# Sandwich layer on one core: the residual formed by VectorE from unnormalised attention, its shift added with the gate's norm, other norms on ScalarE

## The edit

Layer norm over the attention output is scale and shift per row. The change forms the residual as `x + att * rstd` in one VectorE instruction per tile, leaving out the shift `-mean * rstd`; a shift that is the same over a row drops out of the next layer norm, and it is added to the output together with the shift of the gate's norm (`gshift = gshift_part + ashift`). The norm of the residual, and the first norm of the sequences behind the first, go from VectorE (subtract, multiply) to ScalarE (scale and bias), with the biases made on GpSimd. The factor `top[OUT]` leaves the inverse row sums: bias and epsilon are scaled once instead. The copy of the carried column goes from GpSimd to ScalarE. Slots move by one or two, and the hand-written tails of all engines are put in another order.

```diff
@@ -60,15 +60,15 @@
     PROJECT = 33
     ATTEND = 33
     ATT_RSQRT = 34
-    ATT_NORM = 34
-    RESIDUAL = 35
-    RES_STATS = 36
-    RES_RSQRT = 39
-    MIX_IN = 39
-    MIX_HIGH = 40
-    MIX_LOW = 41
-    TURN_MIX = 42
-    DIFF = 45
+    RESIDUAL = 36
+    RES_STATS = 37
+    RES_RSQRT = 40
+    MIX_NORM = 41
+    MIX_HIGH = 41
+    MIX_LOW = 42
+    TURN_MIX = 43
+    DIFF = 46
+    CARRY = 47
     MIX = (48, 50)
     SPLIT = (49, 51)
     SPLIT_LOW = (50, 52)
...
     Q_LOW = -3
-    PREP, PREP_EVERY = 18, 12
-    PREP_LOAD, PREP_STATS, PREP_RSQRT, PREP_NORM, PREP_HIGH, PREP_LOWER, PREP_TURN = -8, 0, 1, 2, 4, 6, 7
+    PREP, PREP_EVERY = 20, 12
+    PREP_LOAD, PREP_STATS, PREP_RSQRT, PREP_NORM, PREP_HIGH, PREP_LOWER, PREP_TURN = -8, 0, 1, 2, 4, 5, 6
...
@@ -477,6 +491,13 @@
                 pool.wait_ge(row_square_made, 1)
                 pool.tensor_tensor(inv_row[:, :], row_square[:, :], minus_half[:, 0:1], ALU.pow).then_inc(inv_row_made, 1)
                 pool.wait_ge(inv_top_made, 1)
+                pool.tensor_scalar(bias_row[:, :], bias_row[:, :], inv_top[:, OUT:OUT + 1], 0.0, ALU.mult,
+                                   ALU.add).then_inc(bias_scaled, 1)
+                pool.tensor_tensor(att_part[:, :], inv_top[:, OUT:OUT + 1], inv_top[:, OUT:OUT + 1],
+                                   ALU.mult).then_inc(att_part_made, 1)
+                pool.wait_ge(att_part_made, 1)
+                for t in range(RT):
+                    pool.tensor_scalar(att_eps[:, t:t + 1], att_part[:, :], EPS, 0.0, ALU.mult, ALU.add).then_inc(att_eps_made, 1)
...
-            def att_rsqrt(h, shifts):
+            def att_rsqrt(h):
                 pool.wait_ge(a_moments, (h + 1) * RT)
+                if h == 0:
+                    pool.wait_ge(att_eps_made, RT)
                 if h >= LEFT:
-                    pool.wait_ge(att_normed, h * RT)
-                pool.tensor_tensor(avar[:, :], amv[:, :, 1], eps[:, :], ALU.add).then_inc(a_eps_added, 1)
-                if shifts > 0:
-                    pool.tensor_tensor(aminus[:, :], zeros[:, :], amv[:, :, 0], ALU.subtract).then_inc(a_mean_turned, 1)
+                    pool.wait_ge(res_made, h * RT)
+                pool.tensor_tensor(avar[:, :], amv[:, :, 1], att_eps[:, :], ALU.add).then_inc(a_eps_added, 1)
                 pool.wait_ge(a_eps_added, h + 1)
                 pool.tensor_tensor(arstd[:, :], avar[:, :], minus_half[:, 0:RT], ALU.pow).then_inc(a_rstd_made, 1)
-                if shifts > 0:
-                    pool.wait_ge(a_rstd_made, h + 1)
-                    pool.wait_ge(a_mean_turned, shifts)
-                    pool.tensor_tensor(ashift[:, :], aminus[:, :], arstd[:, :], ALU.mult).then_inc(a_shift_made, 1)
-
-            def res_rsqrt(h):
+
+            def att_shift(h):
+                pool.wait_ge(a_rstd_made, h + 1)
+                pool.tensor_tensor(aminus[:, :], zeros[:, :], amv[:, :, 0], ALU.subtract).then_inc(a_mean_turned, 1)
+                if h >= 4:
+                    pool.wait_ge(out_made, (h - 3) * RT)
+                pool.wait_ge(a_mean_turned, h + 1)
+                pool.tensor_tensor(ashift[:, h % 4, :], aminus[:, :], arstd[:, :], ALU.mult).then_inc(a_shift_made, 1)
+
+            def res_rsqrt(h, shifts):
                 pool.wait_ge(r_moments, (h + 1) * RT)
                 if h == 0:
                     pool.wait_ge(scales_made, 3 + RT)
-                if h >= LEFT:
+                if h >= 1:
                     pool.wait_ge(mix_in_made, h * RT)
                 pool.tensor_scalar(rvar[:, :], rmv[:, :, 1], EPS, mix_shrink[:, 1:2], ALU.add, ALU.mult).then_inc(r_eps_added, 1)
+                if shifts > 0:
+                    pool.tensor_tensor(rminus[:, :], zeros[:, :], rmv[:, :, 0], ALU.subtract).then_inc(r_mean_turned, 1)
                 pool.wait_ge(r_eps_added, h + 1)
                 pool.tensor_tensor(rrstd[:, :], rvar[:, :], minus_half[:, 0:RT], ALU.pow).then_inc(r_rstd_made, 1)
+                if shifts > 0:
+                    pool.wait_ge(r_rstd_made, h + 1)
+                    pool.wait_ge(r_mean_turned, shifts)
+                    pool.tensor_tensor(rshift[:, :], rminus[:, :], rrstd[:, :], ALU.mult).then_inc(r_shift_made, 1)
...
                     pool.wait_ge(g_mean_turned, shifts)
-                    pool.tensor_tensor(gshift[:, :], gminus[:, :], grstd[:, :], ALU.mult).then_inc(g_shift_made, 1)
-
-            def add_attention(h):
-                if h >= LEFT:
-                    pool.wait_ge(res_made, h * RT)
-                pool.wait_ge(res_in[h % 2], (h // 2 + 1) * 16)
-                if h >= 4:
-                    pool.wait_ge(out_made, (h - 3) * RT)
-                for t in range(RT):
-                    pool.wait_ge(att_normed, h * RT + t + 1)
-                    pool.tensor_tensor(res[:, h % 4, t, :], x_res[:, h % 2, t, :], att[:, h % 2, t, :],
-                                       ALU.add).then_inc(res_made, 1)
+                    pool.tensor_tensor(gshift_part[:, :], gminus[:, :], grstd[:, :], ALU.mult).then_inc(g_part_made, 1)
+                    pool.wait_ge(g_part_made, shifts)
+                    pool.wait_ge(a_shift_made, h + 1)
+                    pool.tensor_tensor(gshift[:, :], gshift_part[:, :], ashift[:, h % 4, :], ALU.add).then_inc(g_shift_made, 1)
...
@@ -723,6 +731,14 @@
             def qk_high():
                 act.wait_ge(w_scale_made, 1)
                 act.activation(qk_hi[:, :, :], pair(QK_BANK[:, :]), ACT.Identity, scale=w_scale[:, 0:1]).then_inc(qk_hi_made, 1)
+
+            def pre_norm(n):
+                i = n % 2
+                act.wait_ge(pre_shift_made, n - NJ + 1)
+                for t in range(NT):
+                    o = rows_of(n)[:, t, :]
+                    act.activation(o, o, ACT.Identity, bias=pshift[:, i, t:t + 1],
+                                   scale=prstd[:, i, t:t + 1]).then_inc(pre_normed, 1)
 
             def planes_high(n):
...
-            def attention_norm(h, shifts):
-                act.wait_ge(a_shift_made, shifts)
-                if h >= LEFT:
-                    act.wait_ge(att_normed, h * RT)
-                for t in range(RT):
-                    act.activation(att[:, h % 2, t, :], att[:, h % 2, t, :], ACT.Identity, bias=ashift[:, t:t + 1],
-                                   scale=arstd[:, t:t + 1]).then_inc(att_normed, 1)
+            def mix_norm(h, shifts):
+                act.wait_ge(r_shift_made, shifts)
+                for t in range(RT):
+                    act.activation(att[:, h % 2, t, :], res[:, h % 4, t, :], ACT.Identity, bias=rshift[:, t:t + 1],
+                                   scale=rrstd[:, t:t + 1]).then_inc(mix_in_made, 1)
...
+
+            def carry(h):
+                act.wait_ge(xt_made, h + 1)
+                if h >= 1:
+                    act.wait_ge(mixed_made[0], h * HALVES)
+                    act.wait_ge(mixed_made[1], h * HALVES)
+                if (h + 1) % PER == 0:
+                    copy(xt[:, (h + 1) % 2, :, 0], zeros[:, :]).then_inc(carried, 1)
+                else:
+                    copy(xt[:, (h + 1) % 2, :, 0], xt[:, h % 2, :, ROWS]).then_inc(carried, 1)
...
-            mix_in_out(H - 5)
             exponents(H - 1, 1)
+            probs_high(H - 1, 0)
+            split_high(H - 6, 1)
             split_high(H - 6, 0)
-            split_high(H - 6, 1)
-            probs_high(H - 1, 0)
-            attention_norm(H - 4, H - 3)
-            split_high(H - 5, 1)
+            mix_norm(H - 5, H - 4)
             probs_high(H - 1, 1)
...
@@ -1016,14 +1049,13 @@
 
             def inverse_sums(h):
                 dve.wait_ge(exp_made, (h + 1) * RT)
-                dve.reciprocal(inv_sum[:, h % 4, :], row_sum[:, h % 4, :]).then_inc(sum_inverted, 1)
-                dve.wait_ge(sum_inverted, h + 1)
-                dve.tensor_scalar(inv_sum[:, h % 4, :], inv_sum[:, h % 4, :], top[:, OUT:OUT + 1], None,
-                                  ALU.mult).then_inc(inv_made, 1)
+                dve.reciprocal(inv_sum[:, h % 4, :], row_sum[:, h % 4, :]).then_inc(inv_made, 1)
 
...
@@ -1087,15 +1120,13 @@
                     dve.bn_aggr(gmv[:, t, :], gst[:, t, :]).then_inc(g_moments, 1)
 
             def add_attention(h):
-                if h >= LEFT:
-                    dve.wait_ge(res_made, h * RT)
+                dve.wait_ge(a_rstd_made, h + 1)
                 dve.wait_ge(res_in[h % 2], (h // 2 + 1) * 16)
                 if h >= 4:
                     dve.wait_ge(out_made, (h - 3) * RT)
                 for t in range(RT):
-                    dve.wait_ge(att_normed, h * RT + t + 1)
-                    dve.tensor_tensor(res[:, h % 4, t, :], x_res[:, h % 2, t, :], att[:, h % 2, t, :],
-                                       ALU.add).then_inc(res_made, 1)
+                    dve.scalar_tensor_tensor(out=res[:, h % 4, t, :], in0=att[:, h % 2, t, :], scalar=arstd[:, t:t + 1],
```

(215 more changed lines are left out.)

84 lines of the change are left out of this document (33 added, 51 removed).

## The computation

```python
def layernorm(x):                    # no learned weights, eps 1e-5
    return (x - mean(x)) / sqrt(var(x) + 1e-5)

# x: [4, 2048, 256] float32
def attention(x):                    # x is layernorm(x)
    q, k, v = split(x @ weight_qkv)  # first and last 64 rows of the contraction in fp16
    s = softmax(q @ k.T / sqrt(256))
    return (s @ v) @ out_w.T + out_b

def ffn(x):                          # x is layernorm(x)
    x_prev = shift_by_one_token(x)   # zero for the first token
    xr = mu_r * x + (1 - mu_r) * x_prev
    xk = mu_k * x + (1 - mu_k) * x_prev
    r = sigmoid(xr @ W_r.T)
    return r * (square(relu(xk @ W_k.T)) @ W_v.T)

x = x + layernorm(attention(layernorm(x)))
out = x + layernorm(ffn(layernorm(x)))
```

## Baseline

| | |
|---|---|
| median of 3 runs | 833.16 us (830.95 to 833.72) |
| profiled execution | 831.39 us |
| its span in the trace | 829.6 us |
| mean granted TensorE clock | 0.989 |
| busy, TensorE / VectorE | 782.6 us (94%) / 759.6 us (92%) |
| busy, ScalarE / GpSimd | 510.0 us (61%) / 479.8 us (58%) |
| chain that ended last | TensorE 61%, VectorE 32%, issue 4%, GpSimd 1% |

### Its profile

One profiled execution on the slowest core, in us unless ns is written; L12 is line 12 of the kernel. 1 busy time (PEld: TensorE's weight loads), 2 busy tenths in 40 slices (PEclk: granted clock), 3 DMA queues, 4 the chain that ended last, 5 costly groups with the idle time before them and its releaser, 6 DMA issues.

```text
span 829.6 us, 16266 instructions
## 1 busy us (share of the span) xinstructions
PE 782.6 (94%) x5765; PEld 568.3 (69%) x5765; DVE 759.6 (92%) x1822; ACT 510.0 (61%) x631; POOL 479.8 (58%) x692
## 2 busy tenths in 40 slices
PE   4879999999999998999999998999999999998983
PEld 3436677777767775777776775777777777777872
DVE  5698989999999999999999999999999999899895
ACT  3375555676666665667656666666766667665453
POOL 2210255577656566576655766656776576567674
PEclk9999999999999999999999999999999999999998
DMA  7565777587757585756676755747767465458301
GB/s 183 115 152 109 152 170 142 122 160 141 155 87 160 124 175 118 146 132 119 158 127 152 151 132 119 160 90 160 140 140 141 105 113 115 108 122 185 83 26 52
DMA packets 365090, 108.69 MB, mean 131 GB/s; under 512 B 338768, under 2 KB 364752, under 8 KB 365008
## 3 DMA queue, kind: packets, MB, share of 16 engines
q1 hardware_dynamic: 365008, 107.64, 62.4%
HBM read 18.75 MB, written 8.39 MB: 33 GB/s over the span
## 4 chain that ended last, share of the span: by engine, by line
PE 61%; DVE 32%; issue 4%; POOL 1%; DMA 1%; SPq 1%; ACT 0%; DVEq 0%; POOLq 0%
DVE p_lo L1010 7%; DVE probs L994 6%; PE S L1308 5%; PE S L1309 5%; PE S L1310 5%; PE S L1312 5%; PE S L1311 5%; PE Y L1329 4%; PE Y L1332 4%; PE Y L1330 4%; PE Y L1331 4%; PE Y L1333 4%; PE M L1276 4%; PE M L1278 4%; PE M L1277 4%
## 5 line engine op out<-in xcount | busy, mean ns | idle before, releaser
L994 DVE TENSOR_SCALAR_CACHE_REDUCE probs<-S 128x512 f32<-128x512 f32 x256 | 172.9, 676 | 18.2 <-PE S L1312 18.2
L745 ACT ACTIVATE probs<-probs,exp_bias,kappa 128x2048 f32<-128x2048 f32 x64 | 134.0, 2093 | 82.7 <-DVE exp_bias L1005 82.0
L1010 DVE TENSOR_TENSOR p_lo<-probs,p_hi 128x2048 f16<-128x2048 f32 x64 | 175.1, 2736 | 2.0 <-ACT p_hi L695 1.9
L1329 PE MATMUL Y<-pt_hi,planes 128*128 128x256 f16 x496 | 135.4, 273 | 0.0
L1330 PE MATMUL Y<-pt_lo,planes 128*128 128x256 f16 x496 | 135.3, 273 | 0.0
L1331 PE MATMUL Y<-pt_hi,planes 128*128 128x256 f16 x496 | 135.3, 273 | 0.0
L1332 PE MATMUL Y<-pt_lo,planes 128*128 128x256 f16 x496 | 135.3, 273 | 0.0
L1333 PE MATMUL Y<-pt_hi,planes 128*128 128x256 f16 x496 | 135.3, 273 | 0.0
L695 ACT ACTIVATE p_hi<-probs 128x2048 f16<-128x2048 f32 x64 | 121.4, 1897 | 18.4 <-DMA pt_lo<-p_lo 18.3
L1308 PE MATMUL S<-turned,q_hi 128*128 128x512 f16 x256 | 97.8, 382 | 15.2 <-DVE q_lo L985 12.1
L1309 PE MATMUL S<-turned,q_lo 128*128 128x512 f16 x256 | 97.8, 382 | 0.0
(11 more groups left out here) (208 smaller groups left out, 2047.9 us busy)
## 6 DMA issues: line engine op xcount, KB each, us to landing
x_res<-in_L_attn_x SPq DMA_DIRECT2D x32, 256.0 KB, 3.1
out_x<-gate SPq DMA_DIRECT2D x32, 256.0 KB, 2.2
xs<-in_L_attn_x SPq DMA_DIRECT2D x28, 128.0 KB, 3.0
xs<-in_L_attn_x SPq DMA_DIRECT2D x14, 256.0 KB, 3.4
pt_hi<-p_hi SPq DMA_TRANSPOSE x62, 4.0
pt_lo<-p_lo SPq DMA_TRANSPOSE x62, 4.0
mxt<-mx SPq DMA_TRANSPOSE x27, 3.3
pt_hi<-in_L_attn_weight_qkv SPq DMA_DIRECT2D x3, 128.0 KB, 3.1
```

What stands on the lines that cost most here:

```text
L994: dve.tensor_scalar(probs[:, h % 2, t, c * BLK:(c + 1) * BLK], S[k % RING][:, :], 1.0, None, ALU.mult, ALU.max, accum_out=chunk_max[:, t, ...
L1010: dve.tensor_tensor(p_lo[:, t, :], probs[:, h % 2, t, :], p_hi[:, t, :], ALU.subtract).then_inc(p_lo_made, 1)
L1329: pe.matmul(to[:, 0, :], low, p_h, start=first, stop=False, skip_group_check=True)
```

## Forecast, written ahead of the run

The prediction took TensorE to set the pace with VectorE close behind, VectorE leading in the last 50 us. From 833 us it took off 6 us in the middle and 3 us in the tail: 824 us, range 815 to 834.

## Timing with the edit

New time over old: 0.9849, so faster.

The changed kernel takes 820.12 us (819.43 to 820.81), the kernel before 833.02 us beside it: 12.9 us less, ratio 0.9849, 95% interval 0.9829 to 0.9870. Its profiled execution has a span of 818.7 us, against 829.6 us.

A forecast was written before the change was run, and what follows sets the result against it.

The forecast's parts named there:

- TensorE sets the pace, VectorE close behind it: Whole kernel: TensorE never idle from 600 to 700 us; in the two stretches before, VectorE 96% and 97% busy.
- The 14 us: Middle stretches of 220 and 200 us: TensorE's instructions would take 213 and 193 us at its pace, about 14 us lost.
- 6 us from the middle: Middle stretches: a lighter VectorE wins back 6 us of the 14 us TensorE loses there.
- VectorE lighter by 50 us: VectorE over the whole kernel: about 93 us removed, about 44 us added by the fused residual, net some 50 of 760.
- The removed terms: VectorE: second inverse-sums instruction 30.1 us, residual norms some 36 us, later sequences' norms 26.6 us; about 93 us in all.
- Part of the price may only move to a neighbour: VectorE: prices partly waiting for GpSimd's hold on a port or the like (two elements took 941 ns); no size given.
- 3 us from the tail: Last 50 us: VectorE leads; one tile pass fewer from attention to residual for each of the last heads saves 3 us.
- The strongest way to the other side: ScalarE's norms wait for GpSimd's shifts, delaying exponents and high parts; VectorE and TensorE starve, 0.2 us a head, 839 us; slower 0.14.

## Looking back

### Why the prediction came out right, and where its terms were off

**The main cause.** VectorE's queue was overfull in the stretches in which the next sequence is prepared: four of their eight heads carry the preparation. TensorE needs 23.70 us a head (five heads without preparation took it 118.48 us). The kernel before gave VectorE 25.27 us of work in such a head, which took 26.03 us, and TensorE waited for instructions of VectorE that came late (7.4 us of waits from 227 to 617 us; in the changed kernel none from 228 to 727 us). Some 3.5 us more were TensorE itself, busy longer on the same matmuls (191.92 and 190.74 us for 1427, against 189.59 and 189.58), in part at a lower granted clock (0.93 on the mean in one of the heads with a wait). With VectorE relieved, eight heads take 189.59 us instead of 195.39, and the next eight 189.58 instead of 194.82: 11.0 us. The opening (1.65 us more in the profiled execution) and the drain (1.5 us less) nearly cancel, and the profiled spans differ by 10.9 us. Both directions were shown. Either of two single reliefs on the kernel before gives most of the 12.9 us: the second instruction of the inverse sums gone, 11.1 us; the first norm of the later sequences moved to ScalarE, 9.5 us. In both, the sixteen heads from 8 to 24 take what they take in the changed kernel (379.7 and 379.2 us against 379.2; 390.2 before). And statistics instructions that nothing reads, added to the changed kernel, cost 2.6 us with seven a head, where a prepared head holds 22.50 us of VectorE's work, but 33 us with fourteen, where it holds 24.80; 15.4 of the 33 us are lost in these sixteen heads.

**Where the line is.** Not at the single head: with the second instruction of the inverse sums gone, a prepared head still held 24.57 us and TensorE idled for 0.15 us. Added up over the six heads from 8 to 13, for which TensorE needs 142.2 us (6 x 23.70), VectorE had 145.3 us of work before and 144.9 us with fourteen statistics a head, and TensorE idled; it had 137.3 us with the first norm moved, 135.2 us with the inverse sums relieved, 133.4 us with seven statistics and 121.0 us after the change, and TensorE did not. One run lies between: in the changed kernel with both norms and the second instruction of the inverse sums back on VectorE it was 140.9 us, and TensorE idled; there VectorE's queue also lost time by waiting for GpSimd's inverse root and for scores. Over how many heads one has to add is not settled: over all eight the kernel before had 188.6 us for TensorE's 189.6.

**TensorE sets the pace, VectorE close behind it: right.** That time was lost from 180 to 600 us, and that a lighter VectorE wins it back, is what happened: TensorE was busy 220 of 220 and 200 of 200 us there after the change. The 14 us were a little high: the 86 matmuls that it does more there are 11.4 us at its pace of 0.133 us (189.59 us for 1427).

**6 us from the middle: mis-sized, 11.0 measured.** The prediction had VectorE 96 to 97% busy over hundreds of microseconds, and from there guessed that less than half of the loss would return. That average hid two kinds of heads. As long as VectorE falls behind in a stretch of heads, work taken off it shortens them, down to TensorE's pace; from there on nothing is gained. The whole loss of the middle returned, but for 0.5 us already with two fifths of the relief (38.6 of 97 us).

**VectorE lighter by 50 us: 97 measured.** The removed terms were priced well: 93 us forecast; the three groups fell by 30.1, 37.5 and 23.8 us, 91.4 in all. The fused residual was priced at the 684 ns of the token mixing and took 484 ns, 28.3 us instead of 44. The rest was not in the sum: the token mixing fell from 82.1 to 63.1 us and the low part of the probabilities from 175.1 to 159.5 us, with the same shapes and counts.

**"Part of the price may only move to a neighbour": not on VectorE.** With the two-element instruction alone gone, VectorE's busy time fell from 759.6 to 721.0 us, 38.6 us for an instruction of 30.1: its neighbour got shorter too (the low part of the probabilities, 175.1 to 162.4 us). GpSimd, which is off the path, got longer instead: busy for 479.8 us before and 501.3 us in that kernel, with three instructions more (692 and 695); its residual adds alone rose from 44.7 to 58.9 us. The whole change takes these adds and the carried columns (39.3 us) from GpSimd, and it is still busy for 477.2 us: it makes the new biases, and its add of gate and residual rose from 46.2 to 88.0 us for the same 62 instructions.

**3 us from the tail: 1.5 measured.** Only the profiled executions show this. That VectorE's work counts there nearly in full did not come: behind head 29 it has 5.8 us less of it (78.36 to 72.57 us), and the drain is 1.5 us shorter. What of it is the new order and what the fused residual was not tried. They don't carry the result, as the two single reliefs of the kernel before bring 11.1 and 9.5 us without either. That 824 us came within 4 us of the measured 820.1 is in part luck: 5 us too little for the middle, 1.5 us too much for the tail, and 1.65 us in the opening that were not in the sum.

**The strongest way to the other side: it did not come.** The norms on ScalarE were to wait for GpSimd's shifts and hold back the exponents. ScalarE's wait for the shift of its norm behind the attention was 58.1 us before; after, the norm of the residual in its list waits 20.3 us for its shift and the norm of the later sequences 11.1 us, in an engine busy for 67% of the span, and TensorE is never idle in the middle.

**What stays open.** The parts of the change are not additive, so there is no share of the 12.9 us for each: putting the residual's norm back alone costs nothing (819.5 us), since the other parts keep VectorE at 22.0 us a head or less from 204 to 726 us. The fused residual alone on the kernel before was not tried. Whether the change gains anything beyond the inverse sums alone (12.9 against 11.1 us) is not resolved, as the intervals of the two ratios overlap (0.9829 to 0.9870, and 0.9845 to 0.9889). Why the opening is longer was not tried either.

### What to carry to other kernels

Cut the trace into the steps of the pipeline, at the same instruction of each, and compare the queues step by step: an engine that is 92% busy over the span may need more than the pace in four steps of eight and be of no consequence elsewhere. Add up a few steps before judging, since a queue that falls behind carries it into the next one. The first small relief where the queue is overfull may then pay nearly everything, the later ones nothing, and gains of parts don't add up. Before a gain is credited to a part, try the smallest part alone.

### What the runs showed of the hardware

A VectorE instruction on two elements took over a microsecond when it met one of GpSimd's. VectorE, then GpSimd, in the kernel before (start, us, instruction):

```profile
227.09 0.16 DVE L1019 RECIPROCAL inv_sum<-row_sum 128x2 f32<-128x2 f32 x1
227.28 1.08 DVE L1021 TENSOR_SCALAR inv_sum<-inv_sum,top 128x2 f32<-128x2 f32 x1
```

```profile
227.18 1.15 POOL L595 TENSOR_TENSOR xm_lo<-mixed,xm_hi 128x512 f16<-128x512 f32 x1
```

It ends at 228.36, just as GpSimd's subtraction does (228.33); it is placed so in most heads (median 1078 ns, least 228 ns). It goes the other way too. In the changed kernel two of GpSimd's adds, 1.41 us together when alone, take 3.46 us beside VectorE's long subtraction:

```profile
335.06 2.85 DVE L1043 TENSOR_TENSOR p_lo<-probs,p_hi 128x2048 f16<-128x2048 f32 x1
```

```profile
335.72 3.46 POOL L621 TENSOR_TENSOR gate<-gate,res 128x256 f32<-128x256 f32 x2
```

The Trainium skill, page "SBUF — State Buffer", section "Who interferes with whom", states that VectorE and GpSimd share one pair of ports as an exclusive lock, and of VectorE's two-port modes that whoever issues first gets the pair for the whole instruction while the other blocks fully. Both traces look like that: the one that starts second (at 227.28 and at 335.72 us) ends only with the other or behind it. The same section says that a VectorE instruction with at most one input from SBUF, outside the two-port modes, doesn't contend: the spare statistics, at 408 ns each, agree.

A short stall of TensorE was once followed by a lower clock. In the kernel before it waited 2.6 us for the low part of the queries, and the granted clock, at 1.00 (2.4 GHz) around it, was 0.85 and 0.73 on the mean in the two stretches of 4 us, so part of them was granted the lower level of 1.2 GHz:

```profile
314.00:318.00 4.00, 1.36 (x7) 0.49 (x5) 4.00 (x8) 2.51 (x5) 3.84 (x7) 0.85 0.64 133
318.00:322.00 4.00, 4.00 (x21) 2.25 (x19) 3.93 (x8) 1.72 (x3) 2.23 (x2) 0.73 0.00 0
322.00:326.00 4.00, 4.00 (x34) 3.11 (x33) 4.00 (x12) 4.00 (x5) 1.38 (x1) 1.00 0.06 13
```

The second stretch got through 21 matmuls where the next got through 34. The first ten matmuls behind the wait took 3.17 us. A like wait of 2.6 us eight heads later left the clock at 1.00 (497.74 to 523.78 us) and the same ten matmuls took 1.64 us, so it does not follow each time.
